# Dropping GpSimd's passes that take 1 off x before the second layer's elu, and lowering the third layer's output bias by 1 once

## The chip, the cores and the metric

The kernel runs on all 8 cores of one Trainium2 chip. Each core has 16 of the 128 graphs and shares nothing with the others. The metric is the device time of the slowest core in microseconds (us), the median of several runs.

## What is computed

x has 128 graphs of 128 nodes with 256 features. Four graph layers follow one another, each with a layer norm (without scale and shift) and a relu ahead of it and a residual sum behind it.

```python
def _layernorm(x, axis=-1, eps=1e-5):
    m = jnp.mean(x, axis=axis, keepdims=True)
    v = jnp.var(x, axis=axis, keepdims=True)
    return (x - m) / jnp.sqrt(v + eps)
...
h = jnp.maximum(_layernorm(x), 0.0)
x = x + _L0_gnn_ref(h, adj, ...)   # relu mlp, GAT over all nodes, relu mlp, GAT over edges
h = jnp.maximum(_layernorm(x), 0.0)
x = x + _L1_gnn_ref(h, adj, ...)   # GAT with 4 heads; its last line: return jax.nn.elu(h)
h = jnp.maximum(_layernorm(x), 0.0)
x = x + _L2_gnn_ref(h, adj, ...)   # attention with 4 heads; its last line: return out @ wo.T + bo
h = jnp.maximum(_layernorm(x), 0.0)
x = x + _L3_gnn_ref(h, adj, ...)   # attention with one head; its last line: relu(h_prime)
```

What matters for the change: elu(h) is max(h, 0) + min(exp(h), 1) - 1, the layer norm of x + 1 is that of x, and the third layer adds a bias bo to x.

## The kernel before

A core works on 8 units, u = 0 to 7, of two graphs each. `x[u]` is a tile of 128 nodes by 2 x 256 features that stays in SBUF from the load to the store. Nothing loops: every engine runs a list of calls that is written out at the end of its block (PE 316 calls, ACT 407, DVE 436, GpSimd, called POOL here, 112), and one call is one step of one unit, such as `m1(3, 1)` or `b_norm(2, 1, 0)`. The lists interleave the units, so that some four units are under way at a time in different layers. Semaphores link the steps across engines; banks of PSUM and pages of SBUF are handed out by two tables at the head of the file.

Per unit the steps are these.

- First layer: DVE's `a_stats`, POOL's `a_rstd` (L1291, L1293: add eps, power -0.5), DVE's `a_normalise` (L1024), PE's `xt` (transposes, L418), ACT's `xt_hi` and DVE's `xt_lo` (the high and the low part of a product in three matmuls, L407 to L409), PE's `m1`, `h1`, then attention without a mask: DVE's `dots` (L1065) and `diag` (L1072), PE's `s1`, ACT's `lrelu` and `exp`, DVE's `inverse` (L1081), POOL's `norm(u, 0)` (L1306), PE's `p(u, 0)` (transposes, L418), ACT's `pt`, PE's `v1`, DVE's `elu_u` and `elu_f` (L1087, L1099), ACT's `out1_hi` and DVE's `out1_lo` (L1105), PE's `m2`, ACT's `m2_hi` and DVE's `m2_lo` (L1110), PE's `h2` (L407 to L409 with hand_w); then attention with the mask in the same way: `norm(u, 1)`, `p(u, 1)`, `v2`, `y0`.
- Second layer: `b_stats(u, 1)` to `bx(u, 1)`, `f_l1`, `nodes`, DVE's `rows_2` and `rows_3` (L1148) that fill the rows for PE's `s_l1` (L584), POOL's `b_norm(u, 1, g)` (L1316), `bp`, `v_l1`, ACT's `b_e`, DVE's `elu(u)` (L1172, L1175).
- Third layer: the same with `(u, 2)`, DVE's bias of the bank (L1130), `qk`, `s_l2` (L667), POOL's `b_norm(u, 2, g)` and `out_bias` (L1329), PE's `y_l2`.
- Fourth layer: `c_stats` to `y_c`, with POOL's `c_whole` (L1341) and `norm_c` (L1346), and the store.

The step that the change touches is POOL's `x1_less_1(u)`. It adds a tile of -1 to `x[u]` as soon as DVE's `b_normalise(u, 1)` has read `x[u]`, and DVE's `elu(u)` waits for it. `elu(u)` is two instructions:

```python
dve.wait_ge(S["b_e"], at(u, 1, 0))
dve.wait_ge(S["x1_less_1"], at(u, 1, 0))
nc.vector.scalar_tensor_tensor(out=flat(x[u]), in0=bank("1v", u)[:, :], scalar=0.0, in1=flat(x[u]),
                               op0=ALU.max, op1=ALU.add).then_inc(J["1v"].taken, 1)
dve.wait_ge(*taken("1v", u))
nc.vector.scalar_tensor_tensor(out=flat(x[u]), in0=tile("bE", u), scalar=1.0, in1=flat(x[u]), op0=ALU.min, op1=ALU.add).then_inc(S["b_full"], 1)
```

At the start PE has two warming calls that multiply the identity with itself, `warm(0, 0)` (8 products) and `warm(0, 1)` (4 products), L481.

Of the kernel before, what the change touches and what calls it, by code (L numbers as in the profile page):

```python
# [104 lines left out]
def gnn_stack_kernel(nc, ins, out):  # L105
    f32, f32r, bf16, i32 = mybir.dt.float32, mybir.dt.float32r, mybir.dt.bfloat16, mybir.dt.int32
    ALU, ACT, AX = mybir.AluOpType, mybir.ActivationFunctionType, mybir.AxisListType.X
# [4 lines left out]
    P = 128  # L112
    G = 2
# [9 lines left out]
    with ctx:  # L123
# [108 lines left out]
        def a_dst(u):  # L232
# [111 lines left out]
        with nc.Block() as block:  # L344
# [44 lines left out]
            def _(pe):  # L389
# [305 lines left out]
                y0(2); v_l1(1); bp(0, 2, 0); m1(6, 1); bp(0, 2, 1); m1(7, 0); m1(7, 1); v_l2(0); bx(1, 2); bx(2, 1); fold(0, 1); y_l2(0)
                y0(3); f_l1(2); nodes(2, 1); qk(1, "2q"); qk(1, "2k"); m2(4, 0); s_l1(2, 0); s_l1(2, 1); bx(3, 1); m2(4, 1); s_l2(1); x_c(0)
                nodes(1, 2); nodes(3, 1); f_l1(3); bp(2, 1, 0); p(5, 0); h2(4); bp(1, 2, 0); h1(6, 0); bp(2, 1, 1); bp(1, 2, 1); s2(4)
                s_l1(3, 0); s_l1(3, 1); v_l1(2); v1(5, 0); v1(5, 1); p(4, 1); v_l2(1); v2(4); h1(6, 1); bp(3, 1, 0); bx(2, 2); h1(7, 0)
# [12 lines left out]
                nodes(7, 2); g_c(6); bp(7, 2, 0); bp(7, 2, 1); s_c(5); v_l2(7); s_c(6); y_l2(7); h_c(5); p_c(5); h_c(6); y_c(4); x_c(7)
                y_c(5); g_c(7); p_c(6); s_c(7); h_c(7); y_c(6); p_c(7); y_c(7)

            @block.scalar
            def _(act):
# [193 lines left out]
                weight_hi(0, 10); h1(1, 1); weight_hi(0, 11); pt(0, 0); weight_hi(0, 12); m1(2, 0); e1(0, 0); e1(0, 1); e2(0, 0); e2(0, 1)
                m1_hi(2, 0); lrelu(1, 0); out1_hi(0, 0); out1_hi(0, 1); weight_hi(0, 13); m1(2, 1); m1_hi(2, 1); m1(3, 0); exp(1, 0); m2(0)  # L910
                m1_hi(3, 0); m2_hi(0); m1(3, 1); m1_hi(3, 1); pt(1, 0); h1(2, 0); h2(0); e1(1, 0); e1(1, 1); e2(1, 0); e2(1, 1); xt_hi(4)
                xt_hi(5); h1(2, 1); out1_hi(1, 0); lrelu(0, 1); h1(3, 0); out1_hi(1, 1); exp(0, 1); lrelu(2, 0); pt(0, 1); h1(3, 1)
                weight_hi(0, 14); m2(1); m2_hi(1); exp(2, 0); e1(0, 2); m1(4, 0); e2(0, 2); xt_hi(6); h2(1); lrelu(3, 0); pt(2, 0)
                m1_hi(4, 0); exp(3, 0); e1(2, 0); m1(4, 1); e1(2, 1); pt(3, 0); m1(5, 0); e2(2, 0); e1(3, 0); bx_hi(0, 1); m1_hi(4, 1)
                lrelu(1, 1); e2(2, 1); out1_hi(2, 0); f_hi(0); exp(1, 1); rows_l1(0); copy_nodes(0); out1_hi(2, 1); pt(1, 1); b_lrelu(0, 0)
                b_lrelu(0, 1); e2(3, 0); e1(3, 1); e1(1, 2); b_exp(0, 1, 0); out1_hi(3, 0); e2(1, 2); b_exp(0, 1, 1); h1(4, 0); m2(2)
                m2_hi(2); h1(4, 1); m1_hi(5, 0); b_pt(0, 1, 0); b_pt(0, 1, 1); e2(3, 1); out1_hi(3, 1); m1(5, 1); h2(2); m1_hi(5, 1); b_e(0)
                m2(3); xt_hi(7); m2_hi(3); h1(5, 0); lrelu(4, 0); lrelu(2, 1); exp(4, 0); exp(2, 1); h1(5, 1); bx_hi(0, 2); bx_hi(1, 1)
                h2(3); pt(4, 0); f_hi(1); rows_l1(1); pt(2, 1); query(0); b_lrelu(1, 0); lrelu(3, 1); b_lrelu(1, 1); b_exp(1, 1, 0)
                copy_nodes(1); key(0); e1(2, 2); exp(3, 1); b_exp(1, 1, 1); e2(2, 2); pt(3, 1); b_exp(0, 2, 0); b_pt(1, 1, 0); e1(3, 2)  # L920
# [356 lines left out]
            def _(pool):  # L1277
# [129 lines left out]
```

## Time and profile before

| | us |
|---|---|
| median of 3 runs | 350.01 (349.89 to 350.13) |
| the profiled execution, its own time | 350.37 |
| its span, core 6, the slowest | 348.6 (cores: 346.7 to 348.6) |
| PE busy in it | 326.5 |
| DVE busy | 286.4 |
| ACT busy | 262.5 |
| POOL busy | 115.7 |

The span is the time from the first to the last instruction of the core; 1.8 us of the execution's own time lie outside of it. Matmuls overlap in PE's pipeline, so PE's busy time counts an overlap as busy once, and a start that was late shows as idle time before a row. In the rows further down, "[1.39 <-POOL page L1306]" behind a row says that the engine had waited 1.39 us, and that the write of POOL's line 1306 ended the wait.

### The profile page before, as it was taken

How to read it: one execution, taken by the hardware profiler on the slowest of the kernel's cores; microseconds unless marked ns; L12 is line 12 of the kernel's file. 1: busy time of each engine (PE TensorE's matmuls, PEld its weight loads, DVE VectorE, ACT ScalarE, POOL GpSimd, SP SyncE). 2: the span in 40 equal slices, each digit the busy share in tenths (PEclk: the TensorE clock that was granted, in tenths of full speed). 3: DMA queues.
4: the chain of work that ended last, by engine and by line, in shares of the span. 5: the costliest groups of instructions: out<-in, count | busy, mean ns of one | idle time of the engine just before them, and what ended most of it. 6: DMA issues, size and time to landing. Idle time of an engine off the chain costs nothing. (4 is left out here: it accounts for less than half of the span.)

```text
span 348.6 us, 7616 instructions; the slowest of 8 cores (346.7 to 348.6 us)
## 1 busy us (share of the span) xinstructions
PE 326.5 (94%) x2520; PEld 296.1 (85%) x2520; DVE 286.4 (82%) x779; ACT 262.5 (75%) x776; POOL 115.7 (33%) x154
## 2 busy tenths in 40 slices
PE   6799989999899999999999999989999999998995
PEld 5787978999699898898898799979988998987874
DVE  5788989999998889997998979997995885774342
ACT  3757966889857999889956898679579979835633
POOL 2131030212404153622514324533355432831530
PEclk9999999999999999999999999999999999999999
DMA  7997000000000000000000000000000000200002
GB/s 166 274 230 244 3 0 3 0 2 1 2 1 2 0 4 0 3 2 1 2 1 2 1 2 0 3 1 2 2 0 4 0 2 2 91 2 33 0 30 92
DMA packets 5510, 10.53 MB, mean 30 GB/s; under 512 B 736, under 2 KB 864, under 8 KB 5472
## 3 DMA queue, kind: packets, MB, share of 16 engines
q1 hardware_dynamic: 5472, 10.04, 10.2%
q8 instruction: 21, 0.34, 0.5%
q14 instruction: 17, 0.14, 0.1%
HBM read 7.94 MB, written 2.10 MB: 29 GB/s over the span
## 5 line engine op out<-in xcount | busy, mean ns | idle before, releaser
L1316 POOL TENSOR_TENSOR page<-page,stat 128x512 f32<-128x512 f32 x32 | 35.3, 1106 | 66.6 <-DVE stat L1161 36.7
L418 PE MATMUL bank<-ident,page 128*128 128x128 f32 x336 | 49.7, 276 | 6.8 <-DVE page L1024 3.0
L418 PEld LDWEIGHTS bank<-ident,page 128*128 128x128 f32 x336 | 38.2, 141 | 13.1 <-DVE page L1024 4.6
L407 PE MATMUL bank<-page_f32r,mlp_w_hi 128*128 128x256 f32 x128 | 38.0, 297 | 2.8 <-DVE page_f32r L1040 2.8
L1291 POOL TENSOR_TENSOR stat<-stat,eps_t 128x2 f32<-128x2 f32 x32 | 9.4, 293 | 85.1 <-DVE stat L1019 85.1
L408 PE MATMUL bank<-page_f32r,mlp_w_hi 128*128 128x256 f32 x128 | 36.1, 282 | 0.0
L409 PE MATMUL bank<-page_f32r,mlp_w_lo 128*128 128x256 f32 x128 | 36.1, 282 | 0.0
L1024 DVE TENSOR_SCALAR page<-x,stat 128x256 f32<-128x256 f32 x64 | 28.5, 489 | 6.0 <-POOL stat L1293 5.9
L1306 POOL TENSOR_TENSOR page<-page,stat 128x256 f32<-128x256 f32 x16 | 10.7, 671 | 57.5 <-DVE stat L1081 57.5
L407 PEld LDWEIGHTS bank<-page_f32r,mlp_w_hi 128*128 128x128 f32 x128 | 24.4, 191 | 3.6 <-DVE page_f32r L1040 3.2
L407 PE MATMUL bank<-fc_w_hi,page_f32r 128*128 128x512 f32 x64 | 26.1, 409 | 0.0
L1293 POOL TENSOR_TENSOR stat<-stat,pow_t 128x2 f32<-128x2 f32 x32 | 25.2, 789 | 2.5
L839 ACT ACTIVATE page<-bank,stat 128x128 f32<-128x128 f32 x64 | 22.7, 381 | 4.5 <-DVE stat L1156 4.4
L409 PE MATMUL bank<-fc_w_hi,page_f32r 128*128 128x512 f32 x64 | 25.0, 391 | 0.0
L408 PE MATMUL bank<-fc_w_lo,page_f32r 128*128 128x512 f32 x64 | 25.0, 391 | 0.0
L839 ACT ACTIVATE page<-page,stat 128x128 f32<-128x128 f32 x64 | 24.9, 409 | 0.0
L408 PEld LDWEIGHTS bank<-page_f32r,mlp_w_hi 128*128 128x128 f32 x128 | 24.4, 191 | 0.1
L409 PEld LDWEIGHTS bank<-page_f32r,mlp_w_lo 128*128 128x128 f32 x128 | 24.4, 191 | 0.0
L1015 DVE BATCH_NORM_STATS2 stat<-x 128x6 f32<-128x256 f32 x64 | 23.7, 412 | 0.8 <-DMA x<-in_x 0.5
L1065 DVE SCALAR_TENSOR_TENSOR page<-page,fc_a 128x512 f32<-128x512 f32 x32 | 22.4, 737 | 0.9 <-ACT page L744 0.9
L847 ACT ACTIVATE page<-bank 128x512 f32<-128x512 f32 x32 | 18.9, 605 | 3.2 <-PE bank L418 3.2
L1099 DVE SCALAR_TENSOR_TENSOR page<-page 128x512 f32<-128x512 f32 x24 | 18.8, 789 | 0.1
(210 smaller groups left out, 1144.4 us busy)
## 6 DMA issues: line engine op xcount, KB each, us to landing
x<-in_x SPq DMA_DIRECT2D x8, 256.0 KB, 11.0
out<-x SPq DMA_DIRECT2D x8, 256.0 KB, 2.0
page<-in_w_mlp SPq DMA_DIRECT2D x4, 256.0 KB, 6.9
page<-in_w_fc SPq DMA_DIRECT2D x4, 256.0 KB, 7.4
fc_a<-in_a_fc SPq DMA_DIRECT2D x1, 512.0 KB, 10.7
rows<-in_rows SPq DMA_DIRECT2D x1, 512.0 KB, 13.1
page<-in_w_hand SPq DMA_DIRECT2D x1, 256.0 KB, 10.2
page<-in_w_l1T SPq DMA_DIRECT2D x1, 256.0 KB, 13.5
```

The lines of the kernel that those rows point to most:

```text
L407: nc.tensor.matmul(psum, lhs[0], rhs[0], start=start, stop=False)
L408: nc.tensor.matmul(psum, lhs[0], rhs[1], start=False, stop=False)
L409: return nc.tensor.matmul(psum, lhs[1], rhs[0], start=False, stop=stop)
L418: last = nc.tensor.transpose(psum[:, i * P:(i + 1) * P], s, ident[:, :])
L839: last = nc.scalar.activation(z[:, h * N:(h + 1) * N], src[:, h * N:(h + 1) * N], ACT.Exp, bias=row_max(u)[:, g * HEADS + h:g * HEADS + h ...
L847: nc.scalar.activation(tile(f"bpt{l}", u, g), bank(f"{l}p", u, g)[:, :], ACT.Copy).then_inc(J[f"{l}p"].taken, 1)
L1015: last = nc.vector.bn_stats(st[:, g, :], src[:, g, :])
L1024: last = nc.vector.tensor_scalar(xn[:, g, :], src[:, g, :], mv[:, g, 0:1], rs[:, g:g + 1], ALU.subtract, ALU.mult)
L1065: last = nc.vector.scalar_tensor_tensor(out=unused[:, 0:a.shape[2]], in0=h, scalar=1.0, in1=a[:, k, :], op0=ALU.mult, op1=ALU.mult, accum_ ...
L1099: nc.vector.scalar_tensor_tensor(out=dst, in0=tile("e", u, k), scalar=-1.0, in1=rest, op0=ALU.add, op1=ALU.add).then_inc(elu_step("f", u, ...
L1293: return nc.gpsimd.tensor_tensor(rs, ve, pow_t[:, :], ALU.pow)
L1316: nc.gpsimd.tensor_tensor(z, z, spread(row_inv(u)[:, g * HEADS:(g + 1) * HEADS]), ALU.mult).then_inc(S[f"b{l}_norm"], 1)
```

## The change

`x1_less_1(u)` is gone, and with it the semaphore and the wait in `elu(u)`. x stays 1 too high from `elu(u)` on, through the third layer's norm and the sum of its bias: `out_bias(0)` first lowers the bias row by 1, once, on POOL, and so the eight `out_bias(u)` that were there take the 1 off.

```diff
@@ -684,32 +684,32 @@
-                warm(0, 0); xt(0); warm(0, 1); m1(0, 0); m1(0, 1); xt(1); m1(1, 0); m1(1, 1); h1(0, 0); h1(0, 1); xt(2); h1(1, 0); xt(3)
...
+                warm(0, 0); warm(0, 1); xt(0); m1(0, 0); m1(0, 1); xt(1); m1(1, 0); m1(1, 1); h1(0, 0); h1(0, 1); h1(1, 0); fold(0, 0)
...
@@ -1315,17 +1315,14 @@
-                def x1_less_1(u):
-
-                    pool.wait_ge(S["b1_xn_ready"], at(u, 1, 0))
-                    nc.gpsimd.tensor_tensor(x[u][:, :, :], x[u][:, :, :], minus1[:, :].unsqueeze(1).to_broadcast([P, G, F]), ALU.add) \
-                        .then_inc(S["x1_less_1"], 1)
-
                 def out_bias(u):
 
                     pool.wait_ge(S["b2_xn_ready"], at(u, 1, 0))
                     if u == 0:
                         pool.wait_ge(rows_loaded, 16)
+                        links[0] += 1
+                        nc.gpsimd.tensor_tensor(o_b, o_b, minus1[:, :].to_broadcast([P, F]), ALU.add).then_inc(pool_link, 1)
+                        pool.wait_ge(pool_link, links[0])
                     nc.gpsimd.tensor_tensor(x[u][:, :, :], x[u][:, :, :], o_b.unsqueeze(1).to_broadcast([P, G, F]), ALU.add) \
                         .then_inc(S["x_bias"], 1)
```

The lists of calls of PE, ACT, DVE and POOL are written anew from the first line to the last; SP's list and the two tables of banks and pages stay. The calls are the same but for `x1_less_1`.

On POOL, between `b_rstd(1, 1)` and the `b_norm` passes of unit 1: x1_less_1(1) stood behind norm(4, 0) and norm(2, 1). L1324 is the new pass over the bias row, L1326 the line of `out_bias` in the changed file (L1329 before).

```order
-L1306 TENSOR_TENSOR page<-page,stat 128x256 x2
-L1321 TENSOR_TENSOR x<-x,minus 128x512
-L1316 TENSOR_TENSOR page<-page,stat 128x512
-L1306 TENSOR_TENSOR page<-page,stat 128x256
-L1316 TENSOR_TENSOR page<-page,stat 128x512 x2
-L1329 TENSOR_TENSOR x<-x,rows 128x512
-L1316 TENSOR_TENSOR page<-page,stat 128x512
+L1306 TENSOR_TENSOR page<-page,stat 128x256 x3
+L1324 TENSOR_TENSOR rows<-rows,minus 128x256
+L1326 TENSOR_TENSOR x<-x,rows 128x512
+L1316 TENSOR_TENSOR page<-page,stat 128x512 x4
```

norm(3, 1), the bias row's pass and out_bias(0) now stand ahead of b_norm(1, 1, 0).

On DVE, `inverse(1, 0)` before (its RECIPROCAL is the row of L1081, `q_w_lo` and `k_w_lo` are weights' low parts):

```order
L960 TENSOR_TENSOR l_w_lo<-page,l_w_hi 128x512
L1077 TENSOR_REDUCE stat<-page 128x2
L1105 TENSOR_TENSOR page_f32r<-page,page_f32r 128x512
L1046 TENSOR_TENSOR page_f32r<-page,page_f32r 128x512 x2
L960 TENSOR_TENSOR q_w_lo<-page,q_w_hi 128x512
L1015 BN_STATS stat<-x 128x6 x2
L1017 MEMSET carrier 128x1
L1019 BN_AGGR stat<-stat 128x2 x2
L1081 RECIPROCAL stat<-stat 128x2
```

The same in the changed list, whose DVE lines are one higher:

```order
L1078 TENSOR_REDUCE stat<-page 128x2
L1106 TENSOR_TENSOR page_f32r<-page,page_f32r 128x512 x2
L1016 BN_STATS stat<-x 128x6 x2
L1018 MEMSET carrier 128x1
L1020 BN_AGGR stat<-stat 128x2 x2
L1082 RECIPROCAL stat<-stat 128x2
L1047 TENSOR_TENSOR page_f32r<-page,page_f32r 128x512
L1025 TENSOR_SCALAR page<-x,stat 128x256 x2
L961 TENSOR_TENSOR l_w_lo<-page,l_w_hi 128x512
L1047 TENSOR_TENSOR page_f32r<-page,page_f32r 128x512
```

Between `less_max(1, 0)` (the TENSOR_REDUCE) and the reciprocal stood four 128x512 passes, and l_w_lo's ahead of both; now two stand between them, and l_w_lo's, q_w_lo's and the two of L1046 (now L1047) come behind the reciprocal. POOL's `norm(1, 0)` has moved ahead of `a_rstd(5)`, which stood right before it. On PE, `p(1, 0)` with `xt(4)` (the row x6) stood behind the twelve matmuls of `h1(2, 0)`; now it stands ahead of four transposes of `v1(1, 0)` and of `h1(2, 0)`, as its rows in the changed list show (behind the last matmuls of `m2(0, 1)`):

```order
L409 MATMUL bank<-page_f32r,mlp_w_lo 128x256
L418 MATMUL bank<-ident,page 128x128 x6
L519 MATMUL bank<-page 128x128 x4
L407 MATMUL bank<-fc_w_hi,page_f32r 128x512
L408 MATMUL bank<-fc_w_lo,page_f32r 128x512
L409 MATMUL bank<-fc_w_hi,page_f32r 128x512
```

`p(1, 0)` has moved forward by the twelve matmuls of `h1(2, 0)`, and `xt(4)` with it.

## Rows read from the trace of the kernel before

**Rows 1.** The page, part 1: busy time, share of the span, instructions

```profile
PE 326.5 (94%) x2520; PEld 296.1 (85%) x2520; DVE 286.4 (82%) x779; ACT 262.5 (75%) x776; POOL 115.7 (33%) x154
```

**Rows 2.** Windows: stretch, length, busy us of PE, PEld, DVE, ACT, POOL, clock, DMA

```profile
28.00:95.00 67.00, 63.53 (x445) 57.83 (x443) 63.40 (x174) 55.65 (x144) 14.88 (x19) 1.00 0.08 24
95.00:200.00 105.00, 102.51 (x788) 92.81 (x788) 95.90 (x260) 84.57 (x257) 35.53 (x45) 1.00 0.01 1
305.00:349.00 44.00, 36.65 (x286) 32.13 (x285) 20.10 (x53) 19.47 (x61) 13.12 (x18) 0.98 0.08 31
```

**Rows 3.** Waits of PE, by line waited for: us in total, times, longest

```profile
PE bank L418 <- DVE page L1024: 3.0, 4, 1.0
...
PE bank L418 <- POOL page L1306: 1.8, 2, 1.4
...
PE bank L616 <- ACT page L858: 0.9, 1, 0.9
```

**Rows 4.** Source L1321 (x1_less_1) on POOL: durations in ns, minimum, median, maximum

```profile
L1321 POOL TENSOR_TENSOR x<-x,minus x8: 1034/1042/1483, 92.7 to 296.1; 128x512 f32<-128x512 f32 x8
```

**Rows 5.** Timeline of POOL: the pass x1_less_1(0)

```profile
92.67 1.48 POOL L1321 TENSOR_TENSOR x<-x,minus 128x512 f32<-128x512 f32 x1
```

**Rows 6.** Timeline of DVE under that pass and right after

```profile
93.19 1.52 DVE L1065 SCALAR_TENSOR_TENSOR page<-page,fc_a 128x512 f32<-128x512 f32 x1
...
95.24 0.68 DVE L1065 SCALAR_TENSOR_TENSOR page<-page,fc_a 128x512 f32<-128x512 f32 x1
```

**Rows 7.** Timeline of PE right behind

```profile
95.37 0.39 PE L407 MATMUL bank<-hand_w_hi,page_f32r 128*128 128x256 f32 x1 [1.72 <-DVE page_f32r L1110]
```

**Rows 8.** Source L1130: DVE's pass with one input in PSUM, ns as above

```profile
L1130 DVE SCALAR_TENSOR_TENSOR page_f32r<-bank,page_f32r x16: 674/680/692, 77.2 to 313.7; 128x512 fp32r<-128x512 f32 x16
```

**Rows 9.** Sources L1148 and L1024 on DVE, ns as above

```profile
L1148 DVE TENSOR_SCALAR row_pair<-row_pair,head_s,head x8: 406/412/1143, 82.5 to 292.1; 128x256 fp32r<-128x256 f32 x8
...
L1024 DVE TENSOR_SCALAR page<-x,stat x64: 380/406/1360, 5.9 to 334.5; 128x256 f32<-128x256 f32 x64
```

**Rows 10.** Timelines of POOL, DVE and PE at x1_less_1(4)

```profile
197.57 1.03 POOL L1321 TENSOR_TENSOR x<-x,minus 128x512 f32<-128x512 f32 x1
...
197.61 1.14 DVE L1148 TENSOR_SCALAR row_pair<-row_pair,head_s,head 128x256 fp32r<-128x256 f32 x1
...
197.75 0.28 PE L545 MATMUL bank<-mask_gt,ident_bf 128*128 128x256 bf16 x1 [0.39 <-DVE page L1072]
...
198.81 0.39 PE L584 MATMUL bank<-mask_gt,ident_bf 128*128 128x512 bf16 x1 [0.35 <-DVE row_pair L1148]
```

**Rows 11.** Timelines of DVE and PE at x1_less_1(6)

```profile
256.08 1.25 DVE L1065 SCALAR_TENSOR_TENSOR page<-page,rows 128x256 f32<-128x256 f32 x1
...
260.42 0.28 PE L545 MATMUL bank<-mask_gt,ident_bf 128*128 128x256 bf16 x1 [0.81 <-DVE page L1072]
```

**Rows 12.** Timelines of PE and POOL around p(1, 0), and PE at xt(3)

```profile
27.04 0.66 PE L418 MATMUL bank<-ident,page 128*128 128x128 f32 x4 [0.69 <-DVE page L1024]
...
47.43 0.74 PE L418 MATMUL bank<-ident,page 128*128 128x128 f32 x5 [1.39 <-POOL page L1306]
...
44.77 1.94 POOL L1293 TENSOR_TENSOR stat<-stat,pow_t 128x2 f32<-128x2 f32 x1
46.68 0.61 POOL L1306 TENSOR_TENSOR page<-page,stat 128x256 f32<-128x256 f32 x1
```

**Rows 13.** Timelines of PEld and PE at the start: warm(0, 0), warm(0, 1), first m1(1, 0)

```profile
1.85 3.49 PEld L481 LDWEIGHTS bank<-ident 128*128 128x128 f32 x16 [1.85 <-POOL pow_t L1285]
...
7.04 0.97 PEld L481 LDWEIGHTS bank<-ident 128*128 128x128 f32 x8
...
14.54 0.39 PE L407 MATMUL bank<-page_f32r,mlp_w_hi 128*128 128x256 f32 x1 [1.65 <-DVE page_f32r L1040]
```

**Rows 14.** The page, part 5: group of L1024, busy us, mean ns

```profile
L1024 DVE TENSOR_SCALAR page<-x,stat 128x256 f32<-128x256 f32 x64 | 28.5, 489 | 6.0 <-POOL stat L1293 5.9
```

**Rows 15.** The chain that ended last, its piece of v_l1(7)

```profile
303.67 1.94 PE bank L599 x16
```

More of the change, by code:

```diff
@@ L695, in _ @@
[L695 to L698, printed above, removed]
@@ L909, in _ @@
[L909 to L912, printed above, removed]
@@ L913, in _ @@
[L913 to L920, printed above, removed]
@@ new lines, in _ @@
+                elu_f(2, 1); out1_lo(2, 0); f_split(0); m1_lo(4, 0); inverse(1, 1); rows_2(0); elu_u(3, 0); rows_3(0); m1_lo(4, 1)
+                elu_f(3, 0); a_stats(7); b_less_max(0, 0); out1_lo(2, 1); b_less_max(0, 1); elu_u(3, 1); elu_u(1, 2); b_inverse(0, 1, 0)
+                a_normalise(7); b_inverse(0, 1, 1); dots(4, 0, 0); elu_f(1, 2); m2_lo(2); m1_lo(5, 0); dots(4, 0, 1); elu_f(3, 1)
+                diag(4, 0); out1_lo(3, 0); dots(2, 1, 0); out1_lo(3, 1); dots(2, 1, 1); m1_lo(5, 1); y0(1); elu(0); diag(2, 1)
@@ L1346, in norm_c @@
                     nc.gpsimd.tensor_tensor(z, z, spread(row_inv(u)[:, 0:G]), ALU.mult).then_inc(S["c_norm"], 1)
-                a_rstd(0); a_rstd(1); a_rstd(2); a_rstd(3); norm(0, 0); a_rstd(4); a_rstd(5); norm(1, 0); norm(0, 1); a_rstd(6); norm(2, 0)
-                norm(3, 0); b_rstd(0, 1); norm(1, 1); a_rstd(7); b_norm(0, 1, 0); b_norm(0, 1, 1); x1_less_1(0); b_rstd(0, 2); b_rstd(1, 1)
-                norm(4, 0); norm(2, 1); x1_less_1(1); b_norm(1, 1, 0); norm(3, 1); b_norm(1, 1, 1); b_norm(0, 2, 0); out_bias(0)
@@ L1359, in _ @@
-                c_whole(4); out_bias(6); norm_c(3); rstd_c(5); b_rstd(7, 2); rstd_c(6); norm_c(4); c_whole(5); b_norm(7, 2, 0)
-                b_norm(7, 2, 1); c_whole(6); out_bias(7); norm_c(5); rstd_c(7); c_whole(7); norm_c(6); norm_c(7)
+                a_rstd(0); a_rstd(1); a_rstd(2); a_rstd(3); a_rstd(4); norm(0, 0); norm(1, 0); a_rstd(5); norm(0, 1); a_rstd(6); norm(2, 0)
+                norm(3, 0); b_rstd(0, 1); norm(1, 1); a_rstd(7); b_norm(0, 1, 0); b_norm(0, 1, 1); b_rstd(0, 2); b_rstd(1, 1); norm(4, 0)
@@ new lines, in _ @@
+                norm(7, 0); b_rstd(4, 2); b_rstd(5, 1); b_norm(3, 2, 0); out_bias(3); b_norm(3, 2, 1); norm(6, 1); b_norm(5, 1, 0)
+                b_norm(5, 1, 1); rstd_c(3); out_bias(4); b_rstd(6, 1); b_rstd(5, 2); c_whole(1); b_norm(4, 2, 0); b_norm(4, 2, 1)
+                c_whole(2); out_bias(5); norm(7, 1); b_norm(6, 1, 0); b_norm(6, 1, 1); c_whole(3); rstd_c(4); norm_c(0); norm_c(1)
+                b_rstd(6, 2); norm_c(2); b_rstd(7, 1); b_norm(5, 2, 0); b_norm(5, 2, 1); c_whole(4); b_norm(6, 2, 0); b_norm(6, 2, 1)
@@ L1363 @@
+                b_norm(7, 1, 0); b_norm(7, 1, 1); out_bias(6); rstd_c(5); norm_c(3); b_rstd(7, 2); rstd_c(6); norm_c(4); c_whole(5)
+                b_norm(7, 2, 0); b_norm(7, 2, 1); c_whole(6); out_bias(7); norm_c(5); rstd_c(7); norm_c(6); c_whole(7); norm_c(7)
 def kernel(**inputs):
```

228 lines of the change are left out of this document (118 added, 110 removed), and 2 rows, old and new, of the table names.

## The prediction

> **What bounds the kernel now.** I read the views from coarse to fine. The page gives PE 326.5 us of work in a span of 348.6 [rows 1], so no other engine can be the bound on the average. The windows show how close the next one comes: from 28 to 95 us PE is busy 63.53 and DVE 63.40 of 67 us, from 95 to 200 us PE 102.51 and DVE 95.90 of 105, from 305 us on PE 36.65 and DVE 20.10 of 44 [rows 2]. The reader is to see two stretches: up to about 300 us PE works nearly without a pause and waits a little at many places, mostly for DVE, which has no slack of its own; the end is the chain of the last unit. A gain can come in two ways only: PE gets matmuls out of its list (it doesn't here), or PE's waits grow shorter. The list of PE's waits has them by line: 3.0 us for L1024, 1.8 for POOL's L1306, of which one is 1.4 [rows 3]. The removed pass L1321 is in none of them, and nobody waits for it. What it can do to others is to share time with DVE.
>
> **Term 1: the eight passes go.** x1_less_1 takes 1.042 us in the median, 8 times [rows 4], so POOL loses 8.3 us of 115.7. POOL sits idle two thirds of the span, so for its own queue I take nothing: the steps behind a removed pass could start up to 1 us sooner, but they wait for DVE or ACT in nearly all cases.
>
> DVE's instructions become longer while the pass runs. Under x1_less_1(0), at 92.67 for 1.48 us [rows 5], DVE's product for the logits, L1065, takes 1.52 us; the same instruction two rows later, with POOL silent, takes 0.68 [rows 6]: 0.84 us. PE's first matmul behind it had waited 1.72 us for DVE's m2_lo, L1110 [rows 7], which DVE could only start after that product. So 0.8 us of it is on the path. Under x1_less_1(4) DVE's row pass L1148 takes 1.14 [rows 10] where its median is 0.412 [rows 9], 0.7 us, and the two small L1072 ahead of it are some 0.3 longer; PE waits 0.39 and 0.35 us right behind the two [rows 10]. I take these 0.7. Under x1_less_1(6) L1065 over rows of 256 takes 1.25 us against 0.42, and PE waits 0.81 at 260.42 for what follows [rows 11]: 0.8. Of the other five passes, two touch a lengthened instruction for 0.3 and 0.2 us, of which I take 0.3 in all; the rest fall on instructions that are not lengthened, such as L1130, which reads one input from PSUM and never took longer than 692 ns in 16 [rows 8], or on an idle DVE. Sum: 0.8 + 0.7 + 0.8 + 0.3 = 2.6 us, out of 0.84 + 1.0 + 0.83 + 0.5 = 3.2 that DVE is lengthened by.
>
> What is left over as bounds: 0, if each of these waits is taken over by the next late thing, and 8 x 0.84 = 6.7, if every pass cost one full meeting. I take 2.6, since these are the rows of the removed passes themselves.
>
> The Trainium skill (SBUF — State Buffer, section Who interferes with whom) explains the pattern: a DVE instruction with two SBUF inputs or in a two-port mode shares a port pair with GpSimd under an exclusive lock, one with a single SBUF input otherwise does not, and the loser blocks for the whole instruction. By that rule each removed pass could give back its whole 1.04 us, 8.3 in all. The rows bear out which instructions suffer, and give 0.84 for a full meeting and 3.2 for all eight; the sum goes by the rows.
>
> **Term 2: the new order at the start.** PE's largest wait for POOL is 1.39 us at 47.43, where p(1, 0) waits for norm(1, 0) [rows 12]. norm itself took 0.61 us but stood behind a_rstd(5), whose power took 1.94 [rows 12]; before that the reciprocal of inverse(1, 0) came after four passes of 0.68 us. In the new lists exp(1, 0), inverse(1, 0) and norm(1, 0) all stand further forward, and PE's call has twelve matmuls of h1(2, 0) behind it that can't be late. I went through the calls one by one with the durations of the rows and find that norm(1, 0) ends before PE reaches p(1, 0): 1.4 us. The second gain is at 27.04, where xt(3) waited 0.69 us, with some more of pipeline, for DVE's L1024 [rows 12]: xt(2) and xt(3) now stand behind h1(1, 0), fold and s1(0), which were ready: 0.9. Against this, ACT's xt_hi(1) stands behind two weight passes and DVE's a_normalise(0) behind a weight's pass: 0.4 us lost at m1(1, 0), whose first matmul waited 1.65 already [rows 13]. Sum: 1.4 + 0.9 - 0.4 = 1.9 us at about 50 us. DVE comes out ahead by as much, so the lead isn't used up by a wait for DVE right away, and from 50 to 300 us the order is the old one with neighbours exchanged. Bounds: a gain of 3.0, if all of DVE's part is kept, and a loss of 0.4, if the lead is gone by 60 us and the start's loss stays.
>
> **Term 3: what is given back.** The pass over the bias row, 128x256 on POOL, is bounded by half of x1_less_1, 0.52 us, and by norm's 0.61 at the same size [rows 12]; out_bias(0) follows it, both ahead of b_norm(1, 1, 0). POOL is busy 35.5 of 105 us in that stretch [rows 2], so I take nothing for its own time. All 72 long POOL passes that stay move by some tenths and may meet other instructions. I take half of one full meeting, 0.4 us; between ends of 0 (no net change) and the price of the third rival below.
>
> **The tail.** From v_l1(7), at 303.67 in the chain [rows 15], the last 45 us are the steps of unit 7, one after another. Their order and the work ahead of each is as before, and no removed pass lies there (the last starts at 296.1 [rows 4]). Cost: nothing, plus or minus 0.1.
>
> **Sum.** -2.6 - 1.9 + 0.4 = -4.1 us, from the profiled execution's 350.37 to 346.27. The median of the runs lies 0.36 below that execution, so the forecast is **345.9 us**.
>
> **Rivals.**
>
> 1. Only one term gets through. For it: PE's waits are spread thin, and a lead of 2 us can be eaten by the next step that DVE or ACT hasn't ready; L1321 itself is in no list of waits. If the removed meetings were slack, the time is 350.0 - 1.9 = 348.1; if the early lead is lost by 95 us, 350.0 - 2.6 + 0.4 = 347.8. Against it: DVE is as busy as PE up to 95 us, so an early DVE carries the lead along. Chance 0.22.
> 2. More than both. The new lists also exchange neighbours where PE waits now: 3.0 us for L1024 and 0.9 for ACT's L858 [rows 3]. Of L1024's, 0.69 is counted above and 1.0, its longest, to the first transposes of all, which leaves 1.3. If these 1.3 and the 0.9 go too, and the 0.4 isn't given back, the time is 345.9 - 2.6 = 343.3. For it: the whole order was written anew. Against it: I see no call there that moved by more than a few places. Chance 0.15.
> 3. Slower: the passes that stay meet more. Today L1024 alone has a mean of 489 ns [rows 14] over a median of 406 [rows 9], 5.3 us in 64, which are POOL's meetings, for only its own kind. The new order puts norm(6, 1) ahead of b_norm(5, 1, 0) and out_bias(0) ahead of b_norm(1, 1, 0). Each additional full meeting costs 0.84 us; six of them on PE's path turn the gain of 4.1 into a loss over 0.7, with 350.0 + 0.9 = 350.9 us. Against it: POOL has 8.3 us less to meet with, and six more on the path is as much again as L1024 has now. Chance 0.07.
> 4. Slower at the start: warm(0, 1) now follows warm(0, 0) directly, and PE is idle between xt(0) and m1(0, 0) where it stood. The 16 loads of the first warm call took 3.49 us, 0.218 each, the 8 of the second 0.97, 0.121 each [rows 13]: the two levels, 1.2 and 2.4 GHz. If the clock falls back in the gap, the 24 matmuls of m1(0) cost 0.12 us more each, 2.9 us, partly taken out of the wait at m1(1, 0). It gives 345.9 + 2.9 = 348.8, and only with the first rival 350.3 and more. Against it: the first transposes, between the two calls, came after a wait of 1.0, the longest of those for L1024 [rows 3], and the loads behind them ran at 0.121. The Trainium skill (TensorE: Matmul & The Clock Gate, section Part 1: The HAM clock gate) says that the clock goes back to half rate when the engine has idled. Chance 0.05.
>
> That the change doesn't do what it says is no rival: the orders show eight L1321 gone and one pass new.
>
> **How the numbers follow.** The forecast, with its own spread of 344.4 to 347.4, has 0.51; the rivals 0.22, 0.15, 0.07 and 0.05. The range goes down to 343.3, the second rival's time, and up to 349.2, above both times of the first rival and the fourth's 348.8; about 0.08 lie above it, 0.08 below. A measurement of this kernel can tell some 0.2%, 0.7 us, from no change. Faster by more than that are the forecast, the second rival and nearly all of the first and the fourth: 0.83. Within it: 0.08. Slower: 0.09, the third rival and a corner of the fourth.
>
> **What would show it.** In the profile after: (a) POOL busy near 108.0 us (115.7 - 8.3 + 0.6); (b) DVE busy lower by 2 to 4 us, L1065 and L1148 without their maxima at the old places; (c) PE's 1.39 us for L1306 gone, h2(0) and v1(1, 0) about 2 us sooner; (d) the wait of 1.72 us for m2_lo near 95 us down to 0.9 or less; (e) from v_l1(7) to the end 45 us as before. The prediction is wrong if DVE's busy time hasn't fallen, if the lead at 50 us is under 1 us, or if it is there and gone by 200.

## The result, and the profile after

The changed kernel takes 346.44 us (median of 4 runs, 346.18 to 347.34), the kernel before in the same comparison 350.07 (349.89 to 351.4). The ratio is 0.9872, with a 95% interval of 0.9841 to 0.9904. Forecast were 345.9 us and a range of 343.3 to 349.2. Runs in which a whole die had been slowed are in none of the counts, medians and means below.

The page of the changed kernel, parts 1 and 5 (busy time; groups with mean ns of one and the idle time before them):

```profile
PE 327.0 (95%) x2520; PEld 298.5 (87%) x2520; DVE 284.5 (83%) x779; ACT 263.0 (77%) x776; POOL 109.1 (32%) x147
...
PEclk9899999999999999999999999999999999999999
...
L418 PE MATMUL bank<-ident,page 128*128 128x128 f32 x336 | 49.3, 275 | 3.7 <-DVE page L1025 1.7
L1316 POOL TENSOR_TENSOR page<-page,stat 128x512 f32<-128x512 f32 x32 | 35.8, 1122 | 45.7 <-DVE stat L1166 29.5
...
L1306 POOL TENSOR_TENSOR page<-page,stat 128x256 f32<-128x256 f32 x16 | 11.9, 747 | 82.2 <-DVE stat L1082 82.2
```

POOL's work went from 115.7 to 109.1 us, near what the eight passes less the new one make, but L1306 rose from 10.7 to 11.9 us: POOL is held up where it meets DVE too. DVE fell by 1.9 us only. PE has the same work, and its transposes L418 wait 3.7 us in place of 6.8. The row of the clock, PEclk, is new in one digit: its second slice, 8.6 to 17.2 us, is an 8, where all were 9. It comes back further down.

The waits of PE (a part of the list) and the windows of the changed kernel (slowest core, 0):

```profile
PE bank L407 <- DVE page_f32r L1041: 3.4, 2, 1.8
...
PE bank L418 <- DVE page L1025: 1.7, 4, 0.5
PE bank L445 <- DVE page_f32r L1131: 0.9, 1, 0.9
PE bank L616 <- ACT page L858: 0.9, 1, 0.9
PE bank L418 <- DVE page L1090: 0.7, 1, 0.7
```

```profile
9.30:28.00 18.70, 16.75 (x93) 14.88 (x94) 15.42 (x48) 11.07 (x23) 4.06 (x6) 0.91 0.94 301
28.00:95.00 67.00, 66.20 (x462) 60.17 (x462) 64.67 (x178) 56.89 (x148) 13.21 (x18) 1.00 0.05 18
95.00:200.00 105.00, 103.34 (x801) 94.19 (x801) 95.23 (x259) 87.19 (x266) 34.84 (x43) 1.00 0.01 1
```

Against [rows 3], the wait for L1306 is gone from the list, and that for L1024 (now L1025) is 1.7 instead of 3.0. Against [rows 2], PE is busy 66.20 of 67 us in the first stretch, from 63.53. The timeline at p(1, 0) shows why: `norm(1, 0)` runs right behind the reciprocal, ahead of a_rstd(5), and PE has no wait there (it had 1.39 [rows 12]).

```profile
41.98 0.98 POOL L1306 TENSOR_TENSOR page<-page,stat 128x256 f32<-128x256 f32 x1 [9.51 <-DVE stat L1082]
42.92 0.24 POOL L1291 TENSOR_TENSOR stat<-stat,eps_t 128x2 f32<-128x2 f32 x1
43.24 0.74 POOL L1293 TENSOR_TENSOR stat<-stat,pow_t 128x2 f32<-128x2 f32 x1
```

**A ruler that doesn't wobble.** The start of the program waits for loads, and one run differs from the next by 1 or 2 us there. From the first matmul of m2(0, 0) on, nothing is loaded that is waited for, and the stretch from it to the first matmul of y_c(7) is the same on all eight cores: before, these two are on core 6

```profile
40.26 0.28 PE L407 MATMUL bank<-page_f32r,mlp_w_hi 128*128 128x256 f32 x1
...
344.28 1.13 PE L684 MATMUL bank<-page 128*128 128x256 f32 x4 [0.47 <-ACT page L904]
```

and after, on core 0,

```profile
40.81 0.28 PE L407 MATMUL bank<-page_f32r,mlp_w_hi 128*128 128x256 f32 x1
...
339.36 1.13 PE L684 MATMUL bank<-page 128*128 128x256 f32 x4 [0.47 <-ACT page L904]
```

so 304.02 and 298.55 us. Over the eight cores the medians are 304.03 and 298.56, and the cores differ by 0.06 and 0.09. The change takes **5.47 us** from this stretch. I call it the stretch, and read every experiment by it; a single profile is enough for 0.2 us. What the whole time loses of it again, at the start and outside the span, has a part of its own.

### The profile page after: what moved, and what is told of

Same layout as the page of the kernel before. It is cut to its first block and busy times, and to the rows that moved or that the text cites. A ratio compares the mean times of both kernels' runs of the same rounds, so it can differ in the third digit from the quotient of the medians.

```text
span 343.6 us, 7601 instructions; the slowest of 8 cores (341.9 to 343.6 us)
## 1 busy us (share of the span) xinstructions
PE 327.0 (95%) x2520; PEld 298.5 (87%) x2520; DVE 284.5 (83%) x779; ACT 263.0 (77%) x776; POOL 109.1 (32%) x147
## 5 line engine op out<-in xcount | busy, mean ns | idle before, releaser
L418 PE MATMUL bank<-ident,page 128*128 128x128 f32 x336 | 49.3, 275 | 3.7 <-DVE page L1025 1.7
L418 PEld LDWEIGHTS bank<-ident,page 128*128 128x128 f32 x336 | 38.4, 141 | 9.1 <-DVE page L1025 3.0
L407 PE MATMUL bank<-page_f32r,mlp_w_hi 128*128 128x256 f32 x128 | 38.9, 304 | 3.5 <-DVE page_f32r L1041 3.4
L1306 POOL TENSOR_TENSOR page<-page,stat 128x256 f32<-128x256 f32 x16 | 11.9, 747 | 82.2 <-DVE stat L1082 82.2
L408 PE MATMUL bank<-page_f32r,mlp_w_hi 128*128 128x256 f32 x128 | 36.7, 287 | 0.0
L1025 DVE TENSOR_SCALAR page<-x,stat 128x256 f32<-128x256 f32 x64 | 27.6, 473 | 4.8 <-POOL stat L1293 4.7
L407 PEld LDWEIGHTS bank<-page_f32r,mlp_w_hi 128*128 128x128 f32 x128 | 25.0, 196 | 4.8 <-DVE page_f32r L1041 3.9
L408 PEld LDWEIGHTS bank<-page_f32r,mlp_w_hi 128*128 128x128 f32 x128 | 25.1, 196 | 0.1
L1066 DVE SCALAR_TENSOR_TENSOR page<-page,fc_a 128x512 f32<-128x512 f32 x32 | 23.6, 773 | 0.0
L1100 DVE SCALAR_TENSOR_TENSOR page<-page 128x512 f32<-128x512 f32 x24 | 17.0, 712 | 0.2
## 6 DMA issues: line engine op xcount, KB each, us to landing
rows<-in_rows SPq DMA_DIRECT2D x1, 512.0 KB, 10.3
```

The costliest lines, as they stand in the source:

```text
L407: nc.tensor.matmul(psum, lhs[0], rhs[0], start=start, stop=False)
L408: nc.tensor.matmul(psum, lhs[0], rhs[1], start=False, stop=False)
L418: last = nc.tensor.transpose(psum[:, i * P:(i + 1) * P], s, ident[:, :])
L1025: last = nc.vector.tensor_scalar(xn[:, g, :], src[:, g, :], mv[:, g, 0:1], rs[:, g:g + 1], ALU.subtract, ALU.mult)
L1066: last = nc.vector.scalar_tensor_tensor(out=unused[:, 0:a.shape[2]], in0=h, scalar=1.0, in1=a[:, k, :], op0=ALU.mult, op1=ALU.mult, accum_ ...
L1100: nc.vector.scalar_tensor_tensor(out=dst, in0=tile("e", u, k), scalar=-1.0, in1=rest, op0=ALU.add, op1=ALU.add).then_inc(elu_step("f", u, ...
```

## The experiments

For the order experiments the calls were sorted by when they ran in the trace of before; those of one stretch of time stand in one order, the others in the other. Nothing is dropped or added by that.

**drop_only.** The text of the changed kernel with the old lists, less the calls of x1_less_1. The first line of PE's list, against the changed kernel's:

```diff
-                warm(0, 0); warm(0, 1); xt(0); m1(0, 0); m1(0, 1); xt(1); m1(1, 0); m1(1, 1); h1(0, 0); h1(0, 1); h1(1, 0); fold(0, 0)
...
+                warm(0, 0); xt(0); warm(0, 1); m1(0, 0); m1(0, 1); xt(1); m1(1, 0); m1(1, 1); h1(0, 0); h1(0, 1); xt(2); h1(1, 0); xt(3)
...
```

> The passes x1_less_1 are dropped and out_bias(0) lowers the bias row, but the four lists keep the old order. In the two traces at hand the stretch from the first matmul of m2(0,0) to that of y_c(7) is 304.0 us on every core before and 298.55 on every core after, so I read this stretch. Theory A (passes collide with DVE on the path): 2.2 to 2.6 us shorter than before, about 301.6, and the waits of PE at 93, 197 and 260 us shrink by 0.8, 0.7 and 0.8. Theory B (the passes were hidden, the new order is the whole gain): 303.7 to 304.0, time as before within 0.3 us.

Stretch 301.23 us, 2.80 less than before; time 347.49 us, ratio 0.9898 (0.9862 to 0.9935). Theory B falls. Since nothing but POOL's passes differs, the two traces can be laid one on the other, and PE's lead grows in five steps: 0.84 us near 93, 0.38 at 147, 0.28 at 173, 0.51 at 197 and 0.82 near 260 (less 0.02 to 0.03 of drift). The rows at 93 and 260 (core 1 of this kernel; PE, then DVE):

```profile
94.77 0.39 PE L407 MATMUL bank<-hand_w_hi,page_f32r 128*128 128x256 f32 x1 [0.88 <-DVE page_f32r L1110]
...
93.42 0.68 DVE L1065 SCALAR_TENSOR_TENSOR page<-page,fc_a 128x512 f32<-128x512 f32 x1
...
254.23 0.42 DVE L1065 SCALAR_TENSOR_TENSOR page<-page,rows 128x256 f32<-128x256 f32 x1
...
257.73 0.28 PE L545 MATMUL bank<-mask_gt,ident_bf 128*128 128x256 bf16 x1
```

L1065 is back at 0.68 from 1.52 [rows 6], PE's wait is 0.88 instead of 1.72 [rows 7]. At 254 us it is back at 0.42 from 1.25, and at s2(7) the wait of 0.81 [rows 11] is gone. At 197 one of PE's two waits went, 0.35 [rows 10], the other, 0.39 for L1072, stayed: b_norm's and norm's meetings are behind it. The step at 147 is one the forecast had at nothing: x1_less_1(2) stood on POOL's queue ahead of norm(5, 0) and b_rstd(3, 1), whose result bx(3, 1) waited for. On core 2 before, and the same place with the pass dropped (POOL):

```profile
146.34 0.66 PE L418 MATMUL bank<-ident,page 128*128 128x128 f32 x4 [0.43 <-DVE page L1024]
...
141.53 1.04 POOL L1321 TENSOR_TENSOR x<-x,minus 128x512 f32<-128x512 f32 x1
142.52 0.61 POOL L1306 TENSOR_TENSOR page<-page,stat 128x256 f32<-128x256 f32 x1
143.10 0.64 POOL L1291 TENSOR_TENSOR stat<-stat,eps_t 128x2 f32<-128x2 f32 x1
```

```profile
141.66 0.62 POOL L1305 TENSOR_TENSOR page<-page,stat 128x256 f32<-128x256 f32 x1 [0.32 <-DVE stat L1081]
142.60 0.55 POOL L1290 TENSOR_TENSOR stat<-stat,eps_t 128x2 f32<-128x2 f32 x1 [0.32 <-DVE stat L1019]
```

The two runs start differently, so the rows are compared from m2(0, 0), which begins at 38.40 us on this core before and at 39.00 without the passes. Counted from there, POOL's b_rstd(3, 1) starts 1.1 us sooner: 0.84 is the lead from 93 us, the rest is new. The row of PE, at 145.74 us in drop_only, has no wait.

**order_only.** The kernel before with the new lists, the passes put back.

```diff
+                norm(4, 0); norm(2, 1); x1_less_1(1); norm(3, 1); out_bias(0); b_norm(1, 1, 0)
...
```

> The kernel before with the new order of all four lists; the eight passes x1_less_1 are put back next to the calls they stood behind, and the bias row's pass is out. Theory A: the order alone gives what is left of 5.5 us once the passes' 2.2 to 2.6 are taken off, so the stretch from m2(0,0) to y_c(7) is about 301.3. Theory B: 298.5 to 298.9, as in the changed kernel.

Stretch 300.69, 3.34 less than before; time 348.18 us, ratio 0.992 (0.9892 to 0.9947). The two single parts give 2.80 + 3.34 = 6.14, more than the 5.47 of both: in the new order the eight passes would cost 2.13 us, not 2.80. This kernel lies between the theories, nearer to A.

**fills_in_place.** The passes are dropped and x is treated as in the changed kernel, but at each place POOL fills a scratch tile twice. It reads nothing.

```diff
+                def x1_less_1(u):
+
+                    pool.wait_ge(S["b1_xn_ready"], at(u, 1, 0))
+                    for _ in range(2):
+                        links[0] += 1
+                        nc.gpsimd.memset(scratch[:, :], 0.0).then_inc(pool_link, 1)
+                        pool.wait_ge(pool_link, links[0])
```

> The passes are dropped, the order is the old one, and where each stood POOL fills a scratch tile twice (128x512, nothing read). If DVE is held up because both engines read SBUF, this is like the passes dropped, 301.2 us from m2(0,0) to y_c(7), and L1065 near 93 and 256 us has its 0.68 and 0.42. If any work of POOL at these places costs it (its queue, its writes), the stretch is 303 to 304 as before.

Stretch 301.92: of the passes' 2.80 us, 2.11 are gone though POOL is nearly as busy as before (two fills take 1.10 to 1.21 us, the pass took 1.04 to 1.48). At 93 and 260 us the lead grows as in drop_only, at 197 by 0.1 less on six cores and by 0.4 less on two. The row under the fills, L1066 (L1065 before), beside them, and L1149 (L1148 before) under the fills at 197 us (core 6):

```profile
93.13 1.10 POOL L1323 MEMSET scratch<- 128x512 bf16 x2
...
92.21 1.52 DVE L1066 SCALAR_TENSOR_TENSOR page<-page,fc_a 128x512 f32<-128x512 f32 x1
...
93.67 0.68 DVE L1066 SCALAR_TENSOR_TENSOR page<-page,fc_a 128x512 f32<-128x512 f32 x1
...
197.15 0.67 DVE L1149 TENSOR_SCALAR row_pair<-row_pair,head_s,head 128x256 fp32r<-128x256 f32 x1
```

The first product still lies under b_norm and takes 1.52 us, the second lies under the fills and takes 0.68. So for a product of two tiles in SBUF it is not that POOL works, but that it reads and adds tiles there meanwhile. (The fills' elements also have 2 bytes where the pass wrote 4; no run tells this apart from the reading.) L1149 is another case: it has one tile as input, took 1.14 us under the pass [rows 10], has 0.67 to 0.69 under the fills on all eight cores and 0.40 with POOL silent. So a fill does hold up an instruction of this kind, by less than the pass. What the fills don't give back is 0.7 us, and 0.6 of it lies at 147 us, where PE's wait is 0.62: there the fills stand on POOL's queue as the pass did, and norm(5, 0) right behind them takes 1.10 us instead of 0.61. The Trainium skill (SBUF — State Buffer, section Who interferes with whom) says that a DVE instruction with two SBUF inputs is held up by a GpSimd instruction that reads SBUF and not by one that only writes it; for L1066 the trace agrees, 1.52 against 0.68 us.

**passes_doubled.** The kernel before, each pass made of two that add -0.5.

```diff
-                nc.gpsimd.memset(minus1[:, :], -1.0)
+                nc.gpsimd.memset(minus1[:, :], -0.5)
...
+                    links[0] += 1
+                    nc.gpsimd.tensor_tensor(x[u][:, :, :], x[u][:, :, :], minus1[:, :].unsqueeze(1).to_broadcast([P, G, F]), ALU.add) \
+                        .then_inc(pool_link, 1)
+                    pool.wait_ge(pool_link, links[0])
```

> The kernel before with each x1_less_1 made of two passes that add -0.5 each. From m2(0,0) to y_c(7) it is 304.0 us before, and 301.2 with the passes dropped. If a pass costs what it lengthens on DVE, the second eight cost between nothing and 0.84 us each by where they fall, 1 to 5 us in all: 305 to 309. If the 2.8 us that the first eight cost were POOL's queue (the steps behind a pass start later), the second eight cost about as much again, and each step of the difference sits where a PE wait for POOL follows the pass.

Stretch 309.13 in the median, but here the cores differ: 307.6 to 307.9 on three, 309.1 to 309.3 on five. On the three the second eight passes cost 3.7 us, where the first eight cost 2.8. At 93 us the second half-pass meets m2_lo itself (core 3, POOL, DVE, PE):

```profile
93.88 1.37 POOL L1325 TENSOR_TENSOR x<-x,minus 128x512 f32<-128x512 f32 x1
...
94.28 1.51 DVE L1110 TENSOR_TENSOR page_f32r<-page,page_f32r 128x512 fp32r<-128x512 f32 x1
...
95.85 0.39 PE L407 MATMUL bank<-hand_w_hi,page_f32r 128*128 128x256 f32 x1 [2.54 <-DVE page_f32r L1110]
...
96.92 0.41 PE L408 MATMUL bank<-hand_w_lo,page_f32r 128*128 128x256 f32 x1
```

Its 0.68 becomes 1.51, PE's wait 2.54 from 1.71: 0.83 for one more meeting. And behind that wait the matmuls of this core run at half the clock for a while, which is worth another 1.48 us (see the last section).

**new_to_62**, **new_to_204**, **new_from_204**, **new_204_246** and **old_62_204.** All have the passes dropped, and differ from drop_only or from the changed kernel by the stretch of time whose calls have the new order. PE's list at the cut of new_to_62 (the new order up to there, the old one behind), against the changed kernel's:

```diff
-                m2(0, 1); p(1, 0); xt(4); v1(1, 0); h1(2, 0); v1(1, 1); h2(0); xt(5); h1(2, 1); h1(3, 0); s2(0); h1(3, 1); s1(2); m2(1, 0)
-                p(0, 1); m2(1, 1); v2(0); m1(4, 0); p(2, 0); xt(6); s1(3); h2(1); m1(4, 1); y0(0); v1(2, 0); m1(5, 0); v1(2, 1); p(3, 0)
...
+                m2(0, 1); p(1, 0); xt(4); v1(1, 0); h1(2, 0); v1(1, 1); h2(0); xt(5); h1(2, 1); h1(3, 0); s2(0); h1(3, 1); m2(1, 0); s1(2)
+                p(0, 1); m2(1, 1); m1(4, 0); v2(0); xt(6); s1(3); h2(1); p(2, 0); m1(4, 1); y0(0); v1(2, 0); v1(2, 1); m1(5, 0); p(3, 0)
```

> The passes are dropped; the calls that ran before 62 us in the old trace stand in the new order, all others in the old one. This is term 2 of the forecast with term 1. If a lead of 1.3 us at 62 us carries through to the end, the stretch from m2(0,0) to y_c(7) is 1.3 us shorter than with the passes alone dropped (about 300.3 if that gives 301.6). If the lead is eaten by the next late thing (rival 1), it equals the other to within 0.4 us.

Stretch 300.02, 1.21 less than drop_only. The lead over drop_only is 1.27 at 50 us, and 1.21 of it are still there at the end: no later wait ate it.

> The passes are dropped; only the calls that ran between 204 and 246 us stand in the new order. In the changed kernel's trace the lead over before grows from 2.9 us at 200 us to 4.8 at 240, which the forecast did not have. If it is the new order of these calls, this kernel is about 2 us shorter from m2(0,0) to y_c(7) than with the passes alone dropped. If it is x1_less_1(5) and the passes around it, or the state in which the stretch is entered, the difference is under 0.5 us.

Stretch 301.38, 0.15 more than drop_only. The lead against before is 2.0 at 200 us as in drop_only, 0.66 at 210, 2.87 at 240, and 1.83 at 250: neither of the two results that I had written down. The step into the new order costs some 1.3 us, the new order of these calls then gains 2.2, and the step back to the old one behind them costs 1.0.

> The passes are dropped; calls that ran before 204 us keep the old order, the others have the new one up to the end. The new order of the calls of 204 to 246 us alone led by 2.2 us at 240 and lost it by 250. If the new order behind 246 us is what keeps the lead, this kernel is 1.5 to 2.2 us shorter from m2(0,0) to y_c(7) than with the passes alone dropped (299.0 to 299.7). If the changed kernel's last 1.46 us come from before 204 us, it is 301.2.

Stretch 300.59, 0.64 less than drop_only, and neither of the two again. At the cut from old to new a wait arises that neither list has (core 1): norm(5, 1) comes late on POOL for a PE that now asks for it sooner.

```profile
205.09 0.41 PE L418 MATMUL bank<-ident,page 128*128 128x128 f32 x2 [1.14 <-POOL page L1305]
```

Behind it the kernel gains 1.9 us on drop_only up to the end.

> The changed kernel, but the calls that ran from 62 to 204 us stand in the old order. Against new_to_62 the changed kernel was 0.3 us behind at 200 us and 1.46 ahead at the end. If the parts add, this one is 0.2 to 0.4 us shorter than the changed kernel from m2(0,0) to y_c(7), 298.2, and its time 0.1% below. If the new order from 204 us on needs the new one ahead of it, it is 299 to 300.

Stretch 299.46, 0.9 more than the changed kernel; time 347.51 us, ratio 0.9885 (0.9831 to 0.9939). The parts don't add, and this is no better version.

> The passes are dropped; the calls that ran before 204 us have the new order, the others the old one. From m2(0,0) to y_c(7): with the new order to 62 us 300.0; the changed kernel is 0.9 shorter than the one with the old order from 62 to 204 us. If the three stretches of the order add up, this one is 299.1; if the new order from 62 to 204 us pays only because of what follows, it is 300.0 to 300.3.

Stretch 300.49, so the new order from 62 to 204 us costs 0.47 by itself. It is there for what follows: with it ahead, the new order from 204 us on is worth 300.49 - 298.56 = 1.93 us; with the old one ahead, 300.02 - 299.46 = 0.56. At 218 to 231 us new_to_204 has three waits of PE, 0.38, 0.83 and 0.50 (core 1, the places of before, where they are 0.38, 0.82 and 0.51); the changed kernel has one of 0.40 there.

```profile
218.42 0.85 PE L418 MATMUL bank<-ident,page 128*128 128x128 f32 x6 [0.38 <-POOL page L1306]
225.19 1.09 PE L418 MATMUL bank<-ident,page 128*128 128x128 f32 x8 [0.83 <-DVE page L1025]
228.78 0.38 PE L445 MATMUL bank<-page_f32r,fah_w 128*128 128x256 f32 x1 [0.50 <-DVE page_f32r L1131]
```

```profile
221.35 1.09 PE L418 MATMUL bank<-ident,page 128*128 128x128 f32 x8 [0.40 <-DVE page L1025]
```

**after_again**, **after_warm_split** and **after_old_start** are about the first 40 us. The first is the changed kernel; the second puts one call back,

```diff
-                warm(0, 0); warm(0, 1); xt(0); m1(0, 0); m1(0, 1); xt(1); m1(1, 0); m1(1, 1); h1(0, 0); h1(0, 1); h1(1, 0); fold(0, 0)
+                warm(0, 0); xt(0); warm(0, 1); m1(0, 0); m1(0, 1); xt(1); m1(1, 0); m1(1, 1); h1(0, 0); h1(0, 1); h1(1, 0); fold(0, 0)
```

and the third has the old order for all calls that ran before 30 us.

> The changed kernel once more, for comparison with the next two. From m2(0,0) to y_c(7) 298.55 us; time 0.985 to 0.990 of before.

> The changed kernel, with PE's warm(0, 1) behind xt(0) again. In the changed kernel's profiled run two of eight cores had a granted clock of 0.55 and 0.62 from 9.3 to 13 us, and the slowest core is one of them. If the move of warm(0, 1) is what lets the clock fall (rival 4), no core shows it here, m1(0, 0) takes 1.5 us on each core, and the time is 0.5 to 1.2 us less. If the falls are chance, m2(0,0) and the time are as in the changed kernel.

> The changed kernel, with the calls that ran before 30 us in the old order on all engines. Forecast: the new start loses 0.4 us at m1(1, 0) and wins 0.9 at xt(3). The traces show the wait at xt(3) on two or three of eight cores only, and m2(0,0) on the average 0.5 us later with the new order. If that is the order, m2(0,0) comes back to 39.5 us on the average and the time is 0.3 to 0.8 us less than the changed kernel's; if it is the loads' chance, nothing changes.

The stretch is 298.56, 298.58 and 298.56: as it should be, since they differ ahead of it. The times are 346.64, 346.84 and 347.14 us, the ratios 0.988 (0.985 to 0.9909), 0.988 (0.9849 to 0.9911) and 0.989 (0.986 to 0.9919): no difference that can be told. But the cores tell more. I count the cores of all runs whose mean clock is 0.995 or less: 15 of 208 before, none of 32 in drop_only, 32 of 72 in the changed kernel, 24 of 40 with warm(0, 1) put back, 1 of 40 with the old start. The other kernels with the new start have them too, order_only 21 of 40 and old_62_204 20 of 32. In the changed kernel such a core's span is 343.57 us on the average, that of a core at 0.998 or more 342.29. So the new start does let the clock fall, on nearly half of the cores, and it costs a core 1.3 us; but it isn't warm(0, 1) alone, for with it put back as many fall. The old start cures it and loses as much elsewhere: from h1(0, 0) to m2(0, 0) that mixture takes 23.1 us where both kernels take 21.46 on most cores, and so m2(0, 0) comes at 40.85 us on the average (39.98 in after_again) and its cores at 0.998 or more take 343.59 us against 342.29.

The profiled executions show where the clock falls. In the changed kernel (both runs, 16 cores) it begins to fall at 9.2 to 10.3 us on four cores, in or right behind the 1.4 us or more that PE idles between xt(0) and m1(0, 0), and at 15.3 to 16.1 us on three, behind the wait at m1(1, 0). That wait is 1.96 us on most cores of the new order and was 1.65 in the old one, where no core of the profiled run fell. With warm(0, 1) put back, four of eight cores fall at 16.0 us or later, behind a wait of 1.96 us, and one of the four at 8.1 as well. Core 4 of the changed kernel, then core 4 with the call put back:

```profile
15.30:18.70 3.40, 3.40 (x18) 3.40 (x17) 2.98 (x11) 1.96 (x4) 1.24 (x2) 0.50 1.06 292
```

```profile
9.30:13.00 3.70, 3.41 (x28) 3.34 (x28) 2.01 (x9) 1.64 (x4) 0.89 (x2) 1.00 1.01 348
13.00:19.00 6.00, 4.03 (x24) 3.87 (x23) 5.53 (x13) 5.11 (x11) 0.96 (x2) 0.78 1.07 293
```

So the one call can mend only the first of the two places. That the second comes of the longer wait fits these runs but isn't shown, for none of them shortens that wait alone.

## Why the prediction was nearly right

**What bounds the kernel** was right: PE's waits for DVE, up to some 300 us. PE is the same work in a shorter span.

**Term 1**, 2.6 us for the passes, measured 2.80, with 0.84, 0.51 and 0.82 at the three places priced 0.8, 0.7 and 0.8, and 0.28 at 173 us, where 0.3 had been put for the rest. Two things in it missed. "For its own queue I take nothing" was wrong by 0.38 us at x1_less_1(2), where the forecast had asked who waits for the pass, and not what stands behind it on its queue. And in the new order the passes would have cost only 2.13, so that the sum of the two terms overstates their joint gain by 0.67 for any sizes.

**Term 2** failed in one of its three items. The wait at p(1, 0) was worth nearly what the row said: 1.27 us by 50 us, of the 1.4 taken, and 1.21 reached the end (new_to_62). The 0.9 us at xt(3) were not there: the wait of 0.69 [rows 12] is on cores 6 and 7 alone, and on core 2 of the same run the same transposes follow without any,

```profile
25.37 0.39 PE L409 MATMUL bank<-fc_w_hi,page_f32r 128*128 128x512 f32 x1
25.60 0.60 PE L418 MATMUL bank<-ident,page 128*128 128x128 f32 x4
```

and from h1(0, 0) to m2(0, 0) both kernels take 21.46 us on most cores. I had priced a chance of two cores, the loads', as a property of the order. The loss of 0.4 at m1(1, 0) came as 0.3: from the first matmul of m1(0, 0) to that of m1(1, 0) it is 5.2 us on every core of drop_only and 5.5 to 5.6 on six cores of the changed kernel; on the two others the clock fell there, and it is 6.5 and 6.8. So the start is 0.4 us later, m2(0, 0) at 39.93 us on the average from 39.55, where I had it 0.5 sooner.

**Term 3**, 0.4 us given back, has two parts. The bias row's pass (0.61 us in the changed kernel, 0.79 in drop_only) costs nothing that shows in drop_only. The new meetings of the passes that stay are there on DVE: the page of drop_only has

```profile
PE 325.9 (94%) x2520; PEld 296.2 (86%) x2520; DVE 283.2 (82%) x779; ACT 262.3 (76%) x776; POOL 106.9 (31%) x147
```

so DVE's busy time falls by the 3.2 us of the forecast when the passes go (286.4 to 283.2) and rises by 1.3 again with the new order (284.5; by 1.1 in the mean of the eight cores). That is why it fell by 1.9 only, just short of the 2 to 4 that were to show it. Whether PE pays for any of this no run separates, so the 0.4 stays neither shown nor refuted.

**The rest** is rival 2, which I gave 0.15, come true in part: the new order behind 62 us is worth 300.02 - 298.56 = 1.46 us, above all between 204 and 246. "From 50 to 300 us the order is the old one with neighbours exchanged" was true and the conclusion wasn't: exchanges of a few places take three waits of 0.38 to 0.83 away and leave one of 0.40.

**Rival 4**, 0.05, is there as a mechanism. On core 0 of the profiled run the windows from 9.3 to 13 us have a granted clock of 0.55, on core 1 of the same run 1.00:

```profile
9.30:13.00 3.70, 3.40 (x17) 3.40 (x18) 1.24 (x6) 0.43 (x2) 0.61 (x2) 0.55 0.95 333
```

```profile
9.30:13.00 3.70, 3.48 (x28) 3.24 (x28) 2.02 (x8) 2.02 (x5) 0.89 (x2) 1.00 0.92 314
```

and the matmuls of m1(0, 0) come every 0.21 us on the one and every 0.12 on the other. I had 2.9 us for it, 24 times 0.12, though the two levels of [rows 13] differ by 0.097 a load and give 2.3. A core loses 1.3, since the fall ends within the call and the wait at m1(1, 0) takes a part.

So the sum's parts, by the stretch: -2.80 for the passes, -1.21 for the new order up to 62 us, -1.46 for the rest of it, 5.47 together. Of this the whole time keeps less. Over all runs the mean span of a core fell from 347.83 to 342.88 us, 4.95: the start is 0.5 later. The time minus the slowest core's span rose from 1.82 to 2.60 us on the average, in 26 and 9 runs. I can't say why: with drop_only it is 1.84, in the one run of new_from_204 2.78, with the old start 2.17. That stays open. The forecast of 4.1 us is close to the measured 3.6 (medians; 4.4 by the means of 26 and 9 runs) because errors cancelled: 1.46 and the 0.4 of term 3 too little, 0.9 at the start too much, and 0.8 that lies outside the span. The wait at p(1, 0) and most of term 1 were understood; that the whole came out so near was luck.

The tail was nearly right: from v_l1(7) to y_c(7) 40.7 us before and 40.5 after, 0.2 less where 0.1 was allowed. In drop_only it is 40.7 and in order_only 40.5, so this goes with the order.

## What to carry to other kernels

Price a pass of GpSimd by what it meets, not by its length: lay its row beside DVE's rows of the same time, count the instructions that read two tiles from SBUF (0.83 to 0.84 us each here; L1148, with one tile, lost 0.7), and then look at what stands behind it on its own queue. Before a wait is priced as one that a new order removes, look at the same row on the other cores: what is on one or two of eight is the loads' chance. And pieces of an order don't add: one that looks neutral or costs 0.5 us by itself can be what the next piece stands on, so test a new order whole as well as cut.

## What the runs showed that I had not expected

A wait of PE can cost more than its length. At 93 us of the kernel before PE waits 1.7 us and the matmuls behind it come every 0.12 us. With the passes doubled it waits 2.54 us at the same place, and on five of eight cores the clock falls; the windows of core 7:

```profile
96.00:97.50 1.50, 1.50 (x9) 1.50 (x9) 1.50 (x4) 0.41 (x1) 0.00 (x0) 0.50 0.00 0
97.50:99.00 1.50, 1.50 (x9) 1.50 (x9) 1.41 (x4) 1.50 (x5) 0.00 (x0) 0.50 0.00 0
99.00:101.00 2.00, 2.00 (x19) 2.00 (x18) 2.00 (x9) 0.46 (x1) 0.00 (x0) 0.94 0.01 4
```

The granted clock is 0.50, 1.2 GHz instead of 2.4, for some 3 us, and v_l1(0) comes 60.4 us behind m2(0, 0) on these five cores and 58.9 on the three others: 1.5 us more for a wait that was 0.83 longer. In the middle of a kernel with PE at 94% a lengthened pass of DVE can so be charged nearly three times. This is one run and one place, and the same wait of 2.54 us let the clock fall on five cores and not on the other three.
